# Bias added one head at a time, and the exponentials split by head, in the near steps of a relative-position attention kernel

## The chip, the cores and the metric

The kernel runs on the 8 cores of one Trainium2 chip. Each core computes the rows of 256 queries of the output. The metric is the device time of one launch, in microseconds (us), of the slowest core. Inside a core, five engines work side by side and wait for each other by semaphores: TensorE (PE in the profile, its weight loads PEld), VectorE (DVE), ScalarE (ACT), GpSimd (POOL) and SyncE (SP), which issues most DMAs.

## The reference

```python
xn = layernorm(x)                                   # x: (2048, 128)
q, k, v = heads(xn @ Wq), heads(xn @ Wk), heads(xn @ Wv)   # 16 heads of 64
scores = q @ k.T + position_bias                    # bias depends on key - query only, per head
attn = softmax(scores)                              # over 2048 keys
s = (attn @ v) @ Wo
g = silu(moe(xn))                                   # 8 experts, the top 2 of each token, relu, gates
return x + s * g
```

The position bias comes from a table of 32 buckets. Beyond a distance of 91 tokens it is one constant for each side, so it differs from key to key only near the diagonal.

## The kernel before, in words

A core holds the scores transposed: keys on the 128 partitions, queries along the free axis. Heads are taken in pairs (8 pairs, `NPAIR`); for each pair the 2048 keys are taken in 8 steps of 256 keys (two key tiles), so there are 64 steps. One step's scores for both heads and 256 queries are 128 x 1024 numbers in fp32, which is two PSUM banks, the tensor `ST`: the first head's 512 columns are one bank, the second head's the other. The key blocks are ordered so that only three of the eight steps touch keys near the core's own queries: step 0 (`NEXT`), step 1 (`PREV`) and step 4 (`OWN`). These are the near steps. In them VectorE adds to `ST` what the bias has beyond its constant: in step 0 and step 1 on 90 columns of each head (table `edge`), in step 4 on 256 and then 218 columns of each head (table `tab`). The constant part and minus the maximum of the row come in by one more TensorE product (`LIFT` x `MR`, L620).

What a step does, by engine:

- TensorE: the scores (L615: 12 products of 256 columns, then two at L620 of 512 columns), and between them the products of probabilities with values of three steps earlier (L643, 12 of them, `LAG` = 3), and the work that `TENSOR_STEPS` hangs on each step: the score maxima of the next pair (`max.0` to `max.7`, L672), its keys (`keys_first`, `keys_second`, L689), and the output product of the last pair (L707).
- VectorE, in the order that `VECTOR_STEPS` writes out: `near` (L1139), the maxima (an add of the bias at L1078 where the block is near, then a reduction at L1110), the low part of the keys (L1154), `heads.0` and `heads.1` (L1171, L1176: dividing by the sum and adding to `acc`).
- ScalarE: the exponentials of `ST` into `PR` (L867), then a rounded copy `PH` (L874), and the high part of keys (L879).
- GpSimd: `PL` = `PR` - `PH` (L423).

The waits that matter: the scores of the next step write to the same `ST`, so TensorE waits for the exponentials of the step before (`exp_done`); only the last pair has a second place for them. The exponentials of a near step wait for `near_done`. The work hung on the steps shares two places of two banks, `DB[0]` and `DB[1]`, used in turn in the order of `TWO_BANK_JOBS`; each of these jobs waits until the job two before it in that list has been read. Around step 4 the list is `max.4`, `max.5`, `out_first`, `max.6`, `max.7`, `keys_first.0`. So `max.6` (L672, in step 5) waits until VectorE has reduced `max.5`; `max.7` waits for VectorE's `heads.1`; `keys_first.0` (L689, in step 6) waits until VectorE has reduced `max.6`. The order on VectorE there is `max.4`, `near`, `max.5`, `heads.0`, `heads.1`, `max.6`, `max.7`, `combine`.

SyncE waits for `near_done` too, before it loads the tables for three pairs later.

Of the kernel before, what the change touches and what calls it, by code (L numbers as in the profile page):

```python
# [18 lines left out]
P = 128  # L19
# [6 lines left out]
NQ = QT * P  # L26
# [7 lines left out]
NEAR_STEPS = [KEY_ORDER.index(block) for block in (0, 1, STEPS - 1)]  # L34
OWN, NEXT, PREV = NEAR_STEPS

CH = 512
# [9 lines left out]
NEAR = SAT - 1  # L47
# [7 lines left out]
TR = 3  # L55
RP = 3
# [8 lines left out]
ACT = mybir.ActivationFunctionType  # L65
# [89 lines left out]
def raw(ap):  # L155

    return ap.bitcast(F32)


def build(nc, x, x_own_d, wqT, wkT, wvT, wo, emb, wr, br, w1, b1, w2, b2, diffs, far_rows, ident_c, out):  # L160
    vec = nc.dram_tensor("bias_by_distance", [H, VEC], F32, kind="Internal").ap()
    with ExitStack() as ctx:
# [32 lines left out]
        tab, edge = t_("tab", [P, TR, 2, WIN]), t_("edge", [P, TR, 2, 2, NEAR])  # L195
# [21 lines left out]
        PR = t_("PR", [P, RP, 2, 2, NQ])  # L217
# [38 lines left out]
        near_done, exp_done, hi_done, lo_done, lo2_done = (s_(n) for n in ("near_done", "exp_done", "hi_done", "lo_done", "lo2_done"))  # L256
# [12 lines left out]
        def wait_both(engine, pair, count):  # L269


            for r in range(2):
                engine.wait_ge(pair[r], count)
# [3 lines left out]
        def score_place(n):  # L277

            return DB[len(TWO_BANK_JOBS) % 2] if n > LAST_PAIR and (n - LAST_PAIR) % 2 else ST

        def wait_low_parts(engine, n, tile=1):

            engine.wait_ge(lo_done, 2 * min(n + 1, LAST_PAIR))
            if n >= LAST_PAIR:
                engine.wait_ge(lo2_done, 2 * (n - LAST_PAIR) + 1 + tile)
# [8 lines left out]
        with nc.Block() as block:  # L294
            @block.sync
            def _(sp):
                def load_first_layer(e):

                    if e >= WR:
                        sp.wait_ge(w1_split[e - WR], 1)  # L300
                    sp.dma_start(W1[:, e % WR, :], w1[:, e, :]).then_inc(w1_in[e % WR], 16)

                def load_second_layer(e):

                    if e >= WR:
                        sp.wait_ge(y_ready, share("down", e - WR) + 1)
                    sp.dma_start(W2[:, e % WR, :, :], w2[:, e, :, :]).then_inc(w_in[e % WR], 16)

                def load_tables(p):

                    first = 2 * p * VEC
                    done = tab_in[p % TR]
                    sp.dma_start(tab[:, p % TR, :, :], bass.AP(tensor=vec.tensor, offset=first,
                                                               ap=[[1, P], [VEC, 2], [1, WIN]])).then_inc(done, 16)
                    for h in range(2):
                        sp.dma_start(edge[:, p % TR, h, :, :],
                                     bass.AP(tensor=vec.tensor, offset=first + h * VEC + OFF_NEXT,
                                             ap=[[1, P], [OFF_PREV - OFF_NEXT, 2], [1, NEAR]])).then_inc(done, 16)

                def load_tokens(i):  # L320
                    sp.dma_start(xe[:, i * NT // 2:(i + 1) * NT // 2, :],
                                 x[i * S // 2:(i + 1) * S // 2, :].rearrange("(t p) d -> p t d", p=P)).then_inc(rest_in[i], 16)

                def store_bias():

                    sp.wait_ge(u_saved, 2)
                    sp.dma_start(vec, u_s).then_inc(vec_out, 16)

                def load_output_weights():


                    sp.wait_ge(a_ready, 2)
                    sp.dma_start(WO, wo).then_inc(vo_in, 16)

                def load_row(g):

                    sp.wait_ge(nm_ready, g + 1)
                    for t in range(QT):
                        sp.dma_start(raw(MR[ONE:ONE + 1, g % 2, t * P:(t + 1) * P]), raw(nm[:, t:t + 1])).then_inc(row_in, 16)

                def load_first_tables(p):
                    if p == 0:
                        sp.wait_ge(vec_out, 16)
                    load_tables(p)

                others = {"x": load_tokens, "w1": load_first_layer, "w2": load_second_layer, "tables": load_first_tables,
                          "store": lambda i: store_bias(), "row": load_row, "o": lambda i: load_output_weights()}
                for kind, i in LOAD_ORDER:
                    if kind in loads:
                        place, source, done = loads[kind]  # L350
                        sp.dma_start(place, source).then_inc(done, 16)
                    else:
                        others[kind](i)
                for g in range(NPAIR - 1):
                    if g + TR < NPAIR:
                        sp.wait_ge(near_done, (g + 1) * len(NEAR_STEPS))
                        load_tables(g + TR)
                    load_row(g + 1)
                sp.wait_ge(res_ready[0], 1)
                sp.dma_start(out[0:P, :], y[:, 0, :]).then_inc(out_done, 16)  # L360
                sp.wait_ge(out_done, 32)
# [386 lines left out]
            def _(act):  # L748
# [109 lines left out]

                def exponentials(n):
                    g, s = divmod(n, STEPS)  # L860
                    if s in NEAR_STEPS:
                        act.wait_ge(near_done, g * len(NEAR_STEPS) + sum(step <= s for step in NEAR_STEPS))
                    else:
                        wait_both(act, st_ready, n + 1)
                    if n >= RP:
                        wait_low_parts(act, n - RP)
                    nc.scalar.activation(PR[:, n % RP, :, :, :].rearrange("p i h q -> p h i q"),  # L867
                                         score_place(n)[:, :].rearrange("p (h i q) -> p h i q", i=2, h=2), ACT.Exp).then_inc(exp_done, 1)

                def high_parts(n):  # L870
                    if n >= RS:
# [15 lines left out]
                for n in range(NSTEP):  # L887
                    g, s = divmod(n, STEPS)
                    for kind, i in FIRST_OF_STEP[s]:
                        if g and exists(kind, i, g - 1):  # L890
                            high_keys(i, g - 1)
                    for kind, i in (SCALAR_STEPS if g else FIRST_SCALAR_STEPS)[s]:
                        if kind == "exp":
                            exponentials(n)
                        elif kind == "high":
                            high_parts(n)
                        elif kind == "ctx":
                            if g:
                                save_lower_ctx(g - 1)
                        elif kind in setup:  # L900
                            setup[kind](i)
                        elif exists(kind, i, g):
                            high_keys(i, g)
                    if s == STEPS - 2 and g + 1 < NPAIR:
                        load_second_row(g + 1)
                    if n == GATE_PAIRS[0] * STEPS - 1:
                        gate_of_output()
# [8 lines left out]
            def _(dve):  # L916
# [215 lines left out]
                def near(n):  # L1132
                    g, s = divmod(n, STEPS)
                    wait_both(dve, st_ready, n + 1)

                    view = score_place(n)[:, :].rearrange("p (h i q) -> p i h q", i=2, h=2)

                    def add_bias(part, table):
                        return nc.vector.tensor_tensor(part, part, table, ALU.add)  # L1139

                    if s == OWN:
                        add_bias(view[:, 0, :, :], tab[:, g % TR, :, 0:NQ])
                        last = add_bias(view[:, 1, :, 0:P + NEAR], tab[:, g % TR, :, P:2 * P + NEAR])
                    elif s == NEXT:
                        last = add_bias(view[:, 1, :, NQ - NEAR:NQ], edge[:, g % TR, :, 0, :])
                    else:
                        last = add_bias(view[:, 0, :, 0:NEAR], edge[:, g % TR, :, 1, :])
                    last.then_inc(near_done, 1)

                def low_keys(half, g):  # L1150
                    pair = g + 2 - half
# [48 lines left out]
                for n in range(NSTEP):  # L1200
                    g, s = divmod(n, STEPS)
# [28 lines left out]
                for t in range(QT):  # L1230
# [3 lines left out]
                    for h in range(2):  # L1234
                        last = nc.vector.scalar_tensor_tensor(out=acc[:, t, :], in0=heads[:, h, 0:D], scalar=rz[:, t, h:h + 1],  # L1235
                                                              in1=acc[:, t, :], op0=ALU.mult, op1=ALU.add)
# [78 lines left out]
```

## Time and profile before

| what | value |
| --- | --- |
| runs of the kernel before | 275.62 and 287.0 us, median 281.31 |
| the profiled execution's own time | 273.92 us |
| its span, slowest core (core 2) | 272.1 us; the others 270.3 to 271.9 |
| mean granted TensorE clock of the cores | 0.991 to 0.997 of full speed |
| start of the first step's scores, pair 0 | 64.8 us from the span's start |
| steps of pair 3 | from 140.7 to 166.2 us, then pair 4 |
| busy share: PE, DVE, ACT, POOL | 92%, 71%, 69%, 61% |

The span is the time from the first to the last instruction of the slowest core. About 65 us of it are the set-up (layer norm, projections, most of the experts), about 195 us the 64 steps, the rest the end. One pair of heads takes 25.4 us, and pairs 1 to 6 look the same.

### The profile page before, as it was taken

Reading aid. Unit: us, or ns where it says so; the run is one execution under the profiler, and the core shown is the slowest. Engines: PE = TensorE matmul, PEld = TensorE weight load, DVE = VectorE, ACT = ScalarE, POOL = GpSimd, SP = SyncE. Lnnn points to the kernel's source line nnn. Section 1 sums busy time; section 2 is a strip of 40 time slices with the busy share of each in tenths; the row PEclk is TensorE's granted clock in tenths of the full one; section 3 lists DMA queues with packets and bytes.
Section 4 is the critical chain, followed back from the end, with each engine's and each line's share of the span. In section 5 each row is a group of like instructions: output and inputs, shape, how many; then the busy total and the mean of one; then the engine's idle time right before and its main releaser. Section 6 shows DMA issues by size and latency. Waiting matters only on the chain.

```text
span 272.1 us, 6249 instructions; the slowest of 8 cores (270.3 to 272.1 us)
## 1 busy us (share of the span) xinstructions
PE 251.3 (92%) x2422; PEld 205.3 (75%) x2422; DVE 194.1 (71%) x379; ACT 187.7 (69%) x234; POOL 165.4 (61%) x147
## 2 busy tenths in 40 slices
PE   1897999989889999999999999999999999999992
PEld 0176789978668878887888778788878887877881
DVE  2669686995693679378968896795679378917754
ACT  2278575655767786788677687767786777779750
POOL 2149401123588867977797777779767977790001
PEclk9999799999999999999999999999999999999998
DMA  4998932350013003100300030012000000000000
GB/s 125 251 253 185 217 64 80 101 141 0 1 23 67 1 2 57 31 0 4 87 0 2 1 87 0 2 28 59 2 0 4 0 2 1 4 3 0 2 0 19
DMA packets 17548, 12.99 MB, mean 48 GB/s; under 512 B 10040, under 2 KB 14912, under 8 KB 17520
## 3 DMA queue, kind: packets, MB, share of 16 engines
q1 hardware_dynamic: 14688, 12.31, 19.5%
q10 hardware_dynamic: 2832, 0.29, 0.8%
q8 instruction: 19, 0.31, 0.5%
q14 instruction: 9, 0.07, 0.1%
HBM read 12.38 MB, written 0.20 MB: 46 GB/s over the span
## 4 chain that ended last, share of the span: by engine, by line
PE 69%; DVE 13%; ACT 7%; DMA 5%; issue 4%; ACTq 1%; SPq 0%; DVEq 0%
PE CT L643 24%; PE ST L615 15%; PE DB L689 7%; PE DB L672 5%; PE ST L620 4%; PE CT L559 3%; ACT PR L867 3%; DMA emb_s<-in_emb 3%; DVE mx L1110 3%; DMA W<-in_w 2%; DVE ST L1139 2%; DVE W1S L1154 2%; DVE K L1154 1%; ACT hT L816 1%; PE DB L444 1%
## 5 line engine op out<-in xcount | busy, mean ns | idle before, releaser
L423 POOL TENSOR_TENSOR PL<-PR,PH 128x512 fp32r<-128x512 f32 x112 | 142.3, 1298 | 39.4 <-ACT PH L874 38.7
L867 ACT ACTIVATE PR<-ST 128x1024 f32<-128x1024 f32 x60 | 61.6, 1027 | 40.3 <-DVE ST L1139 26.4
L1110 DVE TENSOR_REDUCE mx<-DB 128x4 f32<-128x1024 f32 x56 | 67.8, 1222 | 8.5 <-PE DB L672 7.3
L874 ACT ACTIVATE PH<-PR 128x1024 fp32r<-128x1024 f32 x64 | 67.9, 1060 | 6.3 <-ACT PR L867 0.4
L643 PE MATMUL CT<-PH,xh 64*128 64x512 f32 x256 | 51.0, 395 | 0.5 <-DVE ctx_s L1161 0.5
L643 PE MATMUL CT<-PH,xl 64*128 64x512 f32 x256 | 50.2, 389 | 0.0
L643 PE MATMUL CT<-PL,xh 64*128 64x512 f32 x256 | 50.1, 388 | 0.0
L615 PE MATMUL ST<-Qh,K 64*128 64x256 f32 x368 | 38.4, 287 | 1.9 <-ACT PR L867 1.4
L615 PEld LDWEIGHTS ST<-Qh,K 64*128 64x128 f32 x368 | 30.1, 184 | 9.2 <-ACT PR L867 6.2
L392 POOL TENSOR_TENSOR W1S<-W,W1S 128x512 fp32r<-128x512 f32 x6 | 7.8, 1297 | 38.0 <-ACT W1S L805 38.0
L1139 DVE TENSOR_TENSOR ST<-ST,edge 128x180 f32<-128x180 f32 x15 | 5.2, 350 | 32.4 <-PE ST L620 32.4
L643 PEld LDWEIGHTS CT<-PH,xl 64*128 64x128 f32 x256 | 24.0, 184 | 5.5
L643 PEld LDWEIGHTS CT<-PL,xh 64*128 64x128 f32 x256 | 24.1, 185 | 5.2
L643 PEld LDWEIGHTS CT<-PH,xh 64*128 64x128 f32 x256 | 24.0, 184 | 4.3 <-DVE ctx_s L1161 0.8
L620 PE MATMUL ST<-MR,LIFT 64*128 64x512 f32 x120 | 23.5, 388 | 0.0
L672 PE MATMUL DB<-K,Qh 64*128 64x512 f32 x80 | 16.4, 410 | 2.2 <-DVE W1S L1154 1.5
L615 PE MATMUL ST<-Ql,K 64*128 64x256 f32 x184 | 18.4, 278 | 0.0
L559 PEld LDWEIGHTS CT<-W,hT 128*128 128x128 f32 x128 | 15.2, 192 | 0.8 <-issue 0.4
L559 PE MATMUL CT<-W,hT 128*128 128x128 f32 x128 | 15.8, 276 | 0.0
L427 POOL TENSOR_TENSOR acc<-acc,y 128x128 f32<-128x128 f32 x1 | 0.5, 454 | 23.6 <-DVE acc L1235 23.6
L615 PEld LDWEIGHTS ST<-Ql,K 64*128 64x128 f32 x184 | 14.1, 185 | 0.0
L1197 DVE TENSOR_TENSOR PL<-PR,PH 128x512 fp32r<-128x512 f32 x16 | 10.3, 688 | 3.4 <-ACT PH L874 3.3
(208 smaller groups left out, 445.4 us busy)
## 6 DMA issues: line engine op xcount, KB each, us to landing
W<-in_w SPq DMA_DIRECT2D x16, 256.0 KB, 5.0
tab<-bias_by_distance SPq DMA_DIRECT2D x8, 384.0 KB, 4.0
edge<-bias_by_distance SPq DMA_DIRECT2D x16, 90.0 KB, 4.3
xe<-in_x SPq DMA_DIRECT2D x2, 512.0 KB, 6.9
PR<-in_wqT SPq DMA_DIRECT2D x1, 512.0 KB, 7.1
PR<-in_wkT SPq DMA_DIRECT2D x1, 512.0 KB, 8.5
PR<-in_wvT SPq DMA_DIRECT2D x1, 512.0 KB, 5.9
PR<-in_wo SPq DMA_DIRECT2D x1, 512.0 KB, 5.2
```

Source lines behind the costliest of these rows:

```text
L423: nc.gpsimd.tensor_tensor(PL[:, n % RS, :, h, :], PR[:, n % RP, :, h, :], raw(PH[:, n % RS, :, h, :]), ALU.subtract).then_inc(lo_done, 1)
L559: last = nc.tensor.matmul(YB[:, t * D:(t + 1) * D], hT[:, e % 2, j, t * P:(t + 1) * P], W2[:, e % WR, j, :], start=j == 0, stop=j == NJ - 1)
L615: nc.tensor.matmul(place[:, r * CH + i * NQ:r * CH + (i + 1) * NQ], keys[lane(r), tile], qs[lane(r), g, :], start=k == i == 0, stop=False, ...
L620: nc.tensor.matmul(place[:, r * CH:(r + 1) * CH], LIFT[lane(r), s, g:g + 1].to_broadcast([DK, P]), MR[lane(r), g % 2, :].unsqueeze(1).to_b ...
L643: last = nc.tensor.matmul(CT[:, r * CH:(r + 1) * CH], tokens_[lane(r), t, :], ps_[lane(r), :], start=t == k == 0, stop=t == NT - 1 and k == 2)
L672: nc.tensor.matmul(place[:, r * CH:(r + 1) * CH], Qh[lane(r), g + 1, t * P:(t + 1) * P], keys[lane(r), c % 2 * CH:(c % 2 + 1) * CH], start ...
L689: last = nc.tensor.matmul(place[:, c * CH:(c + 1) * CH], wk[lane(r), pair, :], xs[lane(r), cs], start=k == 0 and not second, stop=k == 2 a ...
L867: nc.scalar.activation(PR[:, n % RP, :, :, :].rearrange("p i h q -> p h i q"), score_place(n)[:, :].rearrange("p (h i q) -> p h i q", i=2, ...
L874: nc.scalar.activation(PH[:, n % RS, :, :, :], PR[:, n % RP, :, :, :], ACT.Copy).then_inc(hi_done, 1)
L1110: nc.vector.reduce_max(mx[:, :, t, 2 * c:2 * c + 2], place_of("max", j, g)[:, :].rearrange("p (h s k) -> p h s k", h=2, s=2), AX).then_inc ...
L1139: return nc.vector.tensor_tensor(part, part, table, ALU.add)
L1197: nc.vector.tensor_tensor(PL[:, n % RS, i, :, :], PR[:, n % RP, i, :, :], raw(PH[:, n % RS, i, :, :]), ALU.subtract).then_inc(lo2_done, 1)
```

## The change

VectorE's pass over the near columns is split by head, and `near_done` counts twice for each near step, once for each head. The exponentials of a near step become two instructions of 512 columns, each waiting for its own head; `exp_done` is given by the second. The wait for GpSimd (`wait_low_parts`) is written ahead of these waits. SyncE's count is doubled to match.

```diff
-                        sp.wait_ge(near_done, (g + 1) * len(NEAR_STEPS))
+                        sp.wait_ge(near_done, (g + 1) * 2 * len(NEAR_STEPS))
...
                 def exponentials(n):
                     g, s = divmod(n, STEPS)
+                    if n >= RP:
+                        wait_low_parts(act, n - RP)
                     if s in NEAR_STEPS:
-                        act.wait_ge(near_done, g * len(NEAR_STEPS) + sum(step <= s for step in NEAR_STEPS))
+                        for h in range(2):
+                            act.wait_ge(near_done, 2 * (g * len(NEAR_STEPS) + sum(step < s for step in NEAR_STEPS)) + h + 1)
+                            last = nc.scalar.activation(PR[:, n % RP, :, h, :], score_place(n)[:, h * CH:(h + 1) * CH].rearrange("p (i q) -> p i q", i=2), ACT.Exp)
                     else:
                         wait_both(act, st_ready, n + 1)
-                    if n >= RP:
-                        wait_low_parts(act, n - RP)
...
+                    last.then_inc(exp_done, 1)
...
-                    view = score_place(n)[:, :].rearrange("p (h i q) -> p i h q", i=2, h=2)
...
-                    if s == OWN:
-                        add_bias(view[:, 0, :, :], tab[:, g % TR, :, 0:NQ])
-                        last = add_bias(view[:, 1, :, 0:P + NEAR], tab[:, g % TR, :, P:2 * P + NEAR])
...
-                    last.then_inc(near_done, 1)
+                    for h in range(2):
+                        view = score_place(n)[:, h * CH:(h + 1) * CH].rearrange("p (i q) -> p i q", i=2)
+                        if s == OWN:
+                            add_bias(view[:, 0, :], tab[:, g % TR, h, 0:NQ])
+                            last = add_bias(view[:, 1, 0:P + NEAR], tab[:, g % TR, h, P:2 * P + NEAR])
+                        elif s == NEXT:
+                            last = add_bias(view[:, 1, NQ - NEAR:NQ], edge[:, g % TR, h, 0, :])
+                        else:
+                            last = add_bias(view[:, 0, 0:NEAR], edge[:, g % TR, h, 1, :])
+                        last.then_inc(near_done, 1)
```

How it moves VectorE's instructions around step 4 of a middle pair, first before. Here L1139 is `near`, L1078 and L1110 the maxima, L1171 and L1176 `heads`:

```order
L1110 TENSOR_REDUCE mx<-DB 128x2x2
L1139 TENSOR_TENSOR ST<-ST,tab 128x2x256
L1139 TENSOR_TENSOR ST<-ST,tab 128x2x218
L1078 TENSOR_TENSOR DB<-DB,tab 128x2x218
L1110 TENSOR_REDUCE mx<-DB 128x2x2
L1171 RECIPROCAL rz<-DB 128x2
```

And the same place now, where every line number behind L860 is 3 (on VectorE 1 to 3) higher:

```order
L1113 TENSOR_REDUCE mx<-DB 128x2x2
L1140 TENSOR_TENSOR ST<-ST,tab 128x256
L1140 TENSOR_TENSOR ST<-ST,tab 128x218
L1140 TENSOR_TENSOR ST<-ST,tab 128x256
L1140 TENSOR_TENSOR ST<-ST,tab 128x218
L1081 TENSOR_TENSOR DB<-DB,tab 128x2x218
L1113 TENSOR_REDUCE mx<-DB 128x2x2
L1174 RECIPROCAL rz<-DB 128x2
```

Two instructions over both heads became four over one head each; nothing else has moved.

ScalarE around the same step, with what each instruction waits for, before (L867 exponentials, L874 the rounded copy):

```order
L867 ACTIVATE PR<-ST 128x2x2x256 [waits lo_done,near_done]
L874 ACTIVATE PH<-PR 128x1024 [waits exp_done]
L867 ACTIVATE PR<-ST 128x2x2x256 [waits lo_done,st_ready1,st_ready0]
```

and now:

```order
L866 ACTIVATE PR<-ST 128x2x256 [waits near_done,lo_done]
L866 ACTIVATE PR<-ST 128x2x256 [waits near_done]
L877 ACTIVATE PH<-PR 128x1024 [waits exp_done]
L869 ACTIVATE PR<-ST 128x2x2x256 [waits st_ready1,st_ready0,lo_done]
```

The exponentials of the near step are two instructions, and only the first waits for GpSimd's `lo_done`. TensorE's and GpSimd's instructions are the same as before.

## Rows read from the trace of the kernel before

**Rows 1.** The page, part 1: busy time, share of the span, instructions.
```profile
PE 251.3 (92%) x2422; PEld 205.3 (75%) x2422; DVE 194.1 (71%) x379; ACT 187.7 (69%) x234; POOL 165.4 (61%) x147
```

**Rows 2.** Waits: engine, line, releaser: us in total, times, longest us.
```profile
PEld ST L615 <- ACT PR L867: 7.3, 17, 1.1
```

**Rows 3.** Chain of waits, steps 4 and 5 of pair 3: start us, us, what.
```profile
155.28 0.62 DVE ST L1139
...
155.93 1.03 ACT PR L867
...
157.00 0.97 PE ST L615 x12
```

**Rows 4.** VectorE in time order, pairs 3 and 4: start us, us, instruction.
```profile
154.67 1.22 DVE L1139 TENSOR_TENSOR ST<-ST,tab 128x512 f32<-128x512 f32 x2 [0.23 <-PE ST L620]
155.80 0.61 DVE L1078 TENSOR_TENSOR DB<-DB,tab 128x436 f32<-128x436 f32 x1
156.44 1.23 DVE L1110 TENSOR_REDUCE mx<-DB 128x4 f32<-128x1024 f32 x1
...
158.76 0.74 DVE L1176 SCALAR_TENSOR_TENSOR acc<-DB,rz,acc 128x128 f32<-128x128 f32 x2
159.53 2.35 DVE L1110 TENSOR_REDUCE mx<-DB 128x4 f32<-128x1024 f32 x2
...
167.32 0.35 DVE L1139 TENSOR_TENSOR ST<-ST,edge 128x180 f32<-128x180 f32 x1 [2.49 <-PE ST L620]
167.58 1.22 DVE L1154 TENSOR_TENSOR K<-DB,K 128x1024 fp32r<-128x1024 f32 x1
```

**Rows 5.** VectorE in time order, set-up: the same add on single heads.
```profile
46.86 0.25 DVE L1078 TENSOR_TENSOR DB<-DB,edge 128x90 f32<-128x90 f32 x1
...
48.86 0.39 DVE L1078 TENSOR_TENSOR DB<-DB,tab 128x218 f32<-128x218 f32 x1
...
52.95 0.42 DVE L1078 TENSOR_TENSOR CT<-CT,tab 128x256 f32<-128x256 f32 x1
```

**Rows 6.** ScalarE in time order, pairs 3 and 4.
```profile
150.12 0.60 ACT L885 ACTIVATE ctx_s<-CT 128x512 f32<-128x512 f32 x1 [0.27 <-PE CT L643]
150.62 1.05 ACT L874 ACTIVATE PH<-PR 128x1024 fp32r<-128x1024 f32 x1
...
167.71 1.03 ACT L867 ACTIVATE PR<-ST 128x1024 f32<-128x1024 f32 x1 [0.32 <-DVE ST L1139]
```

**Rows 7.** TensorE's weight loads in time order, steps 5 and 6 of pair 3.
```profile
159.55 0.19 PEld L672 LDWEIGHTS DB<-K,Qh 64*128 64x128 f32 x2 [0.17 <-DVE acc L1176]
...
160.81 0.19 PEld L689 LDWEIGHTS DB<-xTh,WKTh 64*128 64x128 f32 x2
```

**Rows 8.** TensorE's products in time order, steps 5 and 6 of pair 3.
```profile
157.00 0.50 PE L615 MATMUL ST<-Qh,W1S 64*128 64x256 f32 x4 [0.18 <-ACT PR L867]
...
158.05 0.39 PE L672 MATMUL DB<-K,Qh 64*128 64x512 f32 x2
158.28 0.39 PE L643 MATMUL CT<-PH,xh 64*128 64x512 f32 x2
...
159.64 0.41 PE L672 MATMUL DB<-K,Qh 64*128 64x512 f32 x2
159.89 0.40 PE L615 MATMUL ST<-Qh,W1S 64*128 64x256 f32 x4
...
160.82 0.49 PE L689 MATMUL DB<-xTh,WKTh 64*128 64x512 f32 x2
161.15 0.39 PE L689 MATMUL DB<-xTl,WKTh 64*128 64x512 f32 x2
```

**Rows 9.** VectorE in time order, pair 0, the maxima after its step 4.
```profile
80.36 2.35 DVE L1110 TENSOR_REDUCE mx<-DB 128x4 f32<-128x1024 f32 x2
```

**Rows 10.** TensorE's products in time order, pair 0, `keys_first.0`.
```profile
82.88 0.40 PE L689 MATMUL DB<-xTh,WKTh 64*128 64x512 f32 x2
83.12 0.39 PE L689 MATMUL DB<-xTl,WKTh 64*128 64x512 f32 x2
```

**Rows 11.** Chain of waits, end of the last pair.
```profile
260.40 5.48 PE CT L643 x47
```

More of the change, by code:

```diff
@@ L860, in exponentials @@
                     g, s = divmod(n, STEPS)
+                    if n >= RP:
+                        wait_low_parts(act, n - RP)
                     if s in NEAR_STEPS:
-                        act.wait_ge(near_done, g * len(NEAR_STEPS) + sum(step <= s for step in NEAR_STEPS))
+                        for h in range(2):
+                            act.wait_ge(near_done, 2 * (g * len(NEAR_STEPS) + sum(step < s for step in NEAR_STEPS)) + h + 1)
+                            last = nc.scalar.activation(PR[:, n % RP, :, h, :], score_place(n)[:, h * CH:(h + 1) * CH].rearrange("p (i q) -> p i q", i=2), ACT.Exp)
                     else:
                         wait_both(act, st_ready, n + 1)
-                    if n >= RP:
-                        wait_low_parts(act, n - RP)
-                    nc.scalar.activation(PR[:, n % RP, :, :, :].rearrange("p i h q -> p h i q"),
-                                         score_place(n)[:, :].rearrange("p (h i q) -> p h i q", i=2, h=2), ACT.Exp).then_inc(exp_done, 1)
+                        last = nc.scalar.activation(PR[:, n % RP, :, :, :].rearrange("p i h q -> p h i q"),
+                                                    score_place(n)[:, :].rearrange("p (h i q) -> p h i q", i=2, h=2), ACT.Exp)
+                    last.then_inc(exp_done, 1)
                 def high_parts(n):
@@ L1134, in near @@
                     wait_both(dve, st_ready, n + 1)
-                    view = score_place(n)[:, :].rearrange("p (h i q) -> p i h q", i=2, h=2)
                     def add_bias(part, table):
                         return nc.vector.tensor_tensor(part, part, table, ALU.add)
-                    if s == OWN:
-                        add_bias(view[:, 0, :, :], tab[:, g % TR, :, 0:NQ])
-                        last = add_bias(view[:, 1, :, 0:P + NEAR], tab[:, g % TR, :, P:2 * P + NEAR])
[L1144 to L1147, printed above, removed]
-                    last.then_inc(near_done, 1)
+                    for h in range(2):
[8 more added lines that the diff above has]
+                        last.then_inc(near_done, 1)
                 def low_keys(half, g):
```

## The prediction

> **What bounds the kernel now.** I began with the page: TensorE is busy 92% of the span, the others 61 to 71% [rows 1]. A change on VectorE and ScalarE can therefore only act through TensorE's waits. The table of waits says where those are: the weight load of the next step's scores waited for the exponentials 17 times, 7.3 us in all [rows 2]. This overstates the loss, since weight loads run ahead of products; the products themselves stand still for less. The chain of waits then shows which near step carries it. In each pair it passes once through VectorE's pass over `ST` and the exponentials behind it, in step 4, and comes back to TensorE at the scores of step 5 [rows 3]: the second half of the pass ends at 155.90, the exponentials run from 155.93 to 156.96, and the scores start at 157.00. There is another, smaller stand in step 0, with the exponentials from 167.71 to 168.74 [rows 6].
>
> The chain names only the last releaser. So I read VectorE and TensorE side by side after step 4. VectorE works without a pause from 154.67, where the pass starts, to the end of the maxima: `max.5` is reduced at 156.44 + 1.23 = 157.67, `heads.1` is done at 158.76 + 0.74 = 159.50, and the two reductions from 159.53 take 2.35 us, of one 1.23, so `max.6` is read at 160.76 [rows 4]. TensorE asks for each of these three. The load of `max.7` begins at 159.55, 0.05 after `heads.1`, and the row names that wait; the load of `keys_first.0` begins at 160.81, 0.05 after the reduction of `max.6` [rows 7]. That second load is late for its product: the product of `keys_first.0` takes 0.49, not 0.39, and the next group follows 0.33 later, where `max.6` was followed after 0.23 [rows 8]. So at step 6 TensorE is held by VectorE's queue already, whose start is the pass of step 4. The two ways to step 6, over the exponentials and over VectorE's queue, are equally long within 0.1 us. This decides the case.
>
> **The change, part by part.**
>
> *VectorE's pass in step 4.* Before: 128x512 then 128x436; they start at 154.67 and 155.28, and the next instruction at 155.80 [rows 3, 4]. So they hold the engine for 0.61 and 0.52, together 1.13. The single-head adds took 0.42 for 256 columns and 0.39 for 218 [rows 5]. Two adds without a link overlap by 0.09: the two L1139 take 1.22 together, and the next starts at 155.80, not 155.89 [rows 4]. That gives 0.33 and 0.30 for each head, 0.64 with rounding, and 1.28 for both. **The pass grows by 0.15 us.** The bounds: nothing, if all start-up hid behind the neighbour; and 2 x (0.42 + 0.39) - 1.13 = 0.49, if nothing overlapped. I take 0.15, since the overlap is read on this very line. The first head is ready 0.34 + 0.39 = 0.73 after the start, the second at 1.37.
>
> *The exponentials in step 4.* A 512-column ScalarE copy from PSUM took 0.60, and the next instruction started 0.50 after it [rows 6]. The first half runs from 0.76 to 1.36. The second waits for its bias: 1.37 + 0.03 = 1.40, and ends at 2.00. Before, the end was at 156.96 - 154.67 = 2.29. **The exponentials end 0.29 us earlier**, and the scores of step 5 can start at 156.71.
>
> *What TensorE makes of it.* From 157.00 everything shifts by -0.29 until the next wait. First, `max.6`: its product would start at 157.76 and, loads running 0.23 ahead, its load at 157.53. But `max.5` is now reduced at 157.67 + 0.15 = 157.82 and the load begins at 157.87. From rows 7 and 8, a load that has waited puts the next group 0.34 behind its own start (159.55 to 159.89, and 160.81 to 161.15). So the next group starts at 158.21, which was 158.28: 0.07 of the gain is left. Second, `max.7`: `heads.1` is done 0.15 later, so its load starts at 159.70 and the scores of step 6 at 160.04, which was 159.89: **0.15 late**. Third, `keys_first.0`: `max.6` is read at 160.91, the load starts at 160.96, and the next group at 161.30, which was 161.15: 0.15 late. From here to the next pair TensorE has no wait that the shift could vanish in: the stands in step 0 and at L1154 in step 3 are counted from TensorE's own instructions. So a middle pair is 0.15 us longer, pairs 1 to 6: 6 x 0.15 = 0.90.
>
> *Pair 0.* The two reductions end at 80.36 + 2.35 = 82.71 [rows 9]. The load behind them can start at 82.76, and 82.76 + 0.34 = 83.10, where the group stands at 83.12 [rows 10]. With 0.15 more it is 83.25: 0.13 late, though the exponentials there too end 0.29 earlier.
>
> *Pair 7.* Its scores have a second place, and TensorE runs without a stand through the last values, one piece of 5.48 us at the end of the chain [rows 11]. Nothing changes.
>
> *Steps 0 and 1.* Before: the pass 0.35, holding VectorE 0.26 [rows 4], the exponentials 1.03. Now the first head takes 0.25 [rows 5], then two exponentials back to back: 0.25 + 0.04 + 0.50 + 0.60 = 1.39 against 0.35 + 0.04 + 1.03 = 1.42. A gain of 0.03 at most in step 0, where TensorE waits; in step 1 it does not. VectorE is held 2 x 0.16 - 0.26 = 0.06 longer, covered by its wait for the product of `max.0`. If that cover were gone, it would cost the same 0.06. I count 0; its bounds are -0.03 and +0.11 for each pair, the latter if the two halves don't overlap (0.60 + 0.04 + 0.60 in place of 1.10 is +0.14).
>
> *The rest.* ScalarE issues 24 instructions more, each holding it some 0.07 (0.50 + 0.60 - 1.03): 1.7 us on an engine busy 69%, in gaps. Its queue behind the exponentials (the copy `PH`, and GpSimd behind it) starts earlier in step 4, and nothing waits for it there. The wait for GpSimd stands ahead of the others now; both have to be met as before, so it costs nothing. SyncE's table loads for three pairs ahead start 0.15 later. The maxima's last result, and the row DMAs that it starts, come 0.15 later, as TensorE does.
>
> **The sum:** 0.90 + 0.13 = +1.0 us. The profiled execution took 273.92 us, so it would take 274.9. The two shown runs are 275.62 and 287.0, with median 281.31; the profiled one is near the lower. I name **275.8 us**, the middle between 274.9 and 275.62 + 1.0 = 276.6.
>
> How a small-instruction rule would see it: the row shows the pass growing by some 0.07 for each added instruction. The Trainium skill (Perfetto Trace Analysis, Optimizing Scalar/DVE Operations) puts the per-instruction overhead of VectorE on PSUM at about 125 ns, and advises grouping where the engine is saturated. By it the pass would grow by 0.25 and the sum, an estimate from that page, would be +1.7 us.
>
> **The rivals.**
>
> *The gain of step 4 stays* (0.17). VectorE's 0.15 would be absorbed: for it speaks that `max.6` had slack before, and that TensorE's end times are modelled to no better than 0.1; against it, that rows 7 show the load 0.05 behind VectorE both times. TensorE's idle stretch before step 5 is 0.18 [rows 8] and the exponentials end 0.29 sooner, so 7 pairs give -1.3 to -2.0: I say 272.2. The same page of the Trainium skill has it so: it states that breaking up instructions may let work be completed sooner where Scalar and Vector are not saturated but cause bubbles elsewhere.
>
> *The two routes cancel* (0.20). The overlap of four short adds is better than read, the extra 0.05 or less: within 0.4 us of before, 274.0.
>
> *Slower by more* (0.15). The halves of the exponentials don't overlap, because the second has a wait of its own. Place: step 0, where TensorE stands for `exp_done`. Price: +0.11 a pair in pairs 1 to 6, 0.7, on top of 1.0: +1.7, 275.6 on the profiled scale. It decides as soon as the second half starts over 0.53 behind the first.
>
> **How the numbers follow.** My forecast (+0.6 to +1.4) has 0.48, the rivals 0.17, 0.20 and 0.15. A measurement of this kernel can tell about 2%, 5.6 us, from no change, and no case reaches that: within 2% gets 0.93. The rest is for effects that I don't see: 0.03 faster, 0.04 slower. The range must also hold what the runs differ by from each other, more than the change does: from 272.5, just above the first rival's time, to 283.0, which is the median 281.31 with the dearest case on it. The likeliest case has 274.5 to 277.
>
> **What would show it.** In the new trace: the four L1140 of step 4 hold VectorE 1.28; the second half of the exponentials ends 2.00 behind the start of the pass; the load of `max.6` waits for VectorE, which it did not; `keys_first.0` starts 6.3 us behind the start of the pass, not 6.15; a pair takes 25.55, not 25.4. The forecast is wrong if TensorE comes to step 6 earlier, measured from the scores of step 4, or if step 0's stand grows.

## The result, and the profile after

The changed kernel takes 277.62 us (median of 11 runs, 276.61 to 280.77), the kernel before, timed beside it, 275.55 us (median of 10 runs). The ratio is 1.0068, with a 95% interval from 1.0046 to 1.0089: **slower by 1.3 to 2.5 us**, where the sum said +1.0. Comparisons leave out executions in which cores of one die ran at a lower clock; the profiled execution of the changed kernel was one of the slower ones (280.77 us), because its core 6 reached the first scores only at 68.9 us, all others between 62.6 and 66.2. So I read it on cores 0 and 1, whose steps are like those of every other core.

The head and part 1 of the page after (it is of core 6):

```profile
span 278.8 us, 6305 instructions; the slowest of 8 cores (271.9 to 278.8 us)
...
PE 254.9 (91%) x2422; PEld 206.5 (74%) x2422; DVE 200.4 (72%) x411; ACT 190.0 (68%) x258; POOL 164.8 (59%) x147
```

Against [rows 1], VectorE has 32 instructions and 6.3 us of busy time more, ScalarE 24 and 2.3. A busy share of 72% for VectorE says no more than 71% did. What tells the story is the length of each step, from the start of its scores to the start of the next one's, worked out from TensorE's rows (us, core 1):

| kernel before, after | step 0 | 1 | 2 | 3 | 4 | 5 | 6 | 7 | pair |
| --- | --- | --- | --- | --- | --- | --- | --- | --- | --- |
| pair 2, before | 2.71 | 4.27 | 3.05 | 2.79 | 3.56 | 2.89 | 3.11 | 3.04 | 25.42 |
| pair 2, after | 2.99 | 4.31 | 3.04 | 2.76 | 3.28 | 3.31 | 3.08 | 3.03 | 25.80 |
| pair 3, before | 2.75 | 4.29 | 3.05 | 2.76 | 3.57 | 2.90 | 3.08 | 3.03 | 25.43 |
| pair 3, after | 2.76 | 4.28 | 3.05 | 2.79 | 3.27 | 3.31 | 3.10 | 3.03 | 25.59 |
| pair 6, before | 2.71 | 4.29 | 3.04 | 2.76 | 3.58 | 2.88 | 2.31 | 2.67 | 24.24 |
| pair 6, after | 2.74 | 4.27 | 3.05 | 2.79 | 3.26 | 3.32 | 2.33 | 3.40 | 25.16 |

Pairs 0 to 6 take 176.27 us before and 178.42 after, 2.15 more, and the last pair is the same. Step 4 is 0.30 shorter in every pair and step 5 is 0.42 longer; the two together are 0.11 to 0.14 longer in each pair and 0.88 us over the seven pairs. But two amounts stand where nothing was expected: step 7 of pair 6, +0.73, and step 0 of pair 2, +0.28. The last 0.26 are spread over the other steps, in pieces of up to 0.08.

**Steps 4 and 5.** VectorE in time order, core 0, pair 3 of the changed kernel, the rows that answer to [rows 4]:

```profile
154.94 1.35 DVE L1140 TENSOR_TENSOR ST<-ST,tab 128x256 f32<-128x256 f32 x4 [0.24 <-PE ST L620]
156.20 0.61 DVE L1081 TENSOR_TENSOR DB<-DB,tab 128x436 f32<-128x436 f32 x1
...
159.93 2.36 DVE L1113 TENSOR_REDUCE mx<-DB 128x4 f32<-128x1024 f32 x2
162.32 0.96 DVE L1121 TENSOR_TENSOR mxb<-mx,far 128x32 f32<-128x32 f32 x1
163.32 0.19 DVE L1124 TENSOR_REDUCE nm<-mxb 128x4 fp32r<-128x32 f32 x1
```

The four adds hold VectorE for 156.20 - 154.94 = 1.26, against 1.13 before. ScalarE's two halves of the exponentials end 155.76 + 1.16 - 154.94 = 1.98 behind the start of the pass, against 2.29 before:

```profile
155.76 1.16 ACT L866 ACTIVATE PR<-ST 128x512 f32<-128x512 f32 x2 [1.40 <-DVE ST L1140]
```

TensorE's weight loads there answer to [rows 7]. First the load of `max.6` before, then three loads after:

```profile
157.82 0.19 PEld L672 LDWEIGHTS DB<-K,Qh 64*128 64x128 f32 x2
```

```profile
158.12 0.19 PEld L672 LDWEIGHTS DB<-K,Qh 64*128 64x128 f32 x2 [0.26 <-DVE mx L1113]
...
159.95 0.19 PEld L672 LDWEIGHTS DB<-K,Qh 64*128 64x128 f32 x2 [0.38 <-DVE acc L1179]
...
161.21 0.19 PEld L689 LDWEIGHTS DB<-xTh,WKTh 64*128 64x128 f32 x2
```

Now `max.6` waits 0.26 for VectorE, which it did not, `max.7` waits 0.38 where it waited 0.17, and `keys_first.0` starts 161.21 - 154.94 = 6.27 behind the start of the pass, against 6.14.

**What was not expected** is in the second row from below of VectorE: the add of the bias constants to the maxima (`combine`, L1121, written `mxb<-mx,far`), 32 columns, takes 0.96 us. The same add before (core 2), then GpSimd around the same place before and after:

```profile
161.92 0.22 DVE L1118 TENSOR_TENSOR mxb<-mx,far 128x32 f32<-128x32 f32 x1
```
```profile
158.20 7.79 POOL L423 TENSOR_TENSOR PL<-PR,PH 128x512 fp32r<-128x512 f32 x6 [1.41 <-ACT PH L874]
```
```profile
158.17 5.04 POOL L423 TENSOR_TENSOR PL<-PR,PH 128x512 fp32r<-128x512 f32 x4 [1.12 <-ACT PH L877]
163.81 2.59 POOL L423 TENSOR_TENSOR PL<-PR,PH 128x512 fp32r<-128x512 f32 x2 [0.60 <-ACT PH L877]
```

GpSimd subtracts at 1.26 us each. Counted from the start of VectorE's pass it began at 3.53 before and at 3.23 after, since the exponentials ended sooner; the add was due at 7.25 before and at 7.38 after. Before, that was at the seam between GpSimd's third and fourth subtraction (158.20 + 3 x 1.26 = 161.98, the add from 161.92). After, it was 0.4 into the fourth, and the add ended at 163.28, 0.07 behind that subtraction's end at 158.17 + 5.04 = 163.21. It is 0.90 to 0.99 in pairs 1 to 6 of all eight cores, and 0.22 in pair 0. Below, this is the collision.

The kernel before stood close to the same collision. Of its 56 such adds, seven on each of eight cores, 54 took 0.21 or 0.22, and two, in pair 5 of cores 3 and 7, took 1.40. Core 3, VectorE and GpSimd:

```profile
211.52 1.40 DVE L1118 TENSOR_TENSOR mxb<-mx,far 128x32 f32<-128x32 f32 x1
```
```profile
207.79 5.05 POOL L423 TENSOR_TENSOR PL<-PR,PH 128x512 fp32r<-128x512 f32 x4 [1.25 <-ACT PH L874]
```

The add ended at 212.92, 0.08 behind GpSimd's 207.79 + 5.05 = 212.84, and on both cores step 0 of the pair behind it took 3.00, where it took 2.71 or 2.72 on the other six. So one such add costs TensorE time in a kernel without the change too.

**Who pays for it.** ScalarE waits for the row maxima that this add leads to, issues two DMAs, and only then takes the exponentials of step 7. The end of pair 6 on core 1, ScalarE and then TensorE, before:

```profile
237.80 1.27 ACTq L845 DMA_DIRECT2D MR<-nm  x2
239.19 1.03 ACT L867 ACTIVATE PR<-ST 128x1024 f32<-128x1024 f32 x1 [0.48 <-PE ST L620]
...
240.27 0.50 PE L615 MATMUL ST<-Qh,K 64*128 64x256 f32 x4
```

and after:

```profile
238.60 1.27 ACTq L845 DMA_DIRECT2D MR<-nm  x2
239.99 1.02 ACT L869 ACTIVATE PR<-ST 128x1024 f32<-128x1024 f32 x1 [1.21 <-issue]
...
241.06 0.50 PE L615 MATMUL ST<-Qh,K 64*128 64x256 f32 x4 [0.83 <-ACT PR L869]
```

TensorE stands 0.83 us for these exponentials. In pairs 1 to 5, step 6 holds `keys_first.0` as well and is 0.8 us longer, and the lateness mostly fits in; it comes out again in step 0 of pair 2, where ScalarE also has the gate's exponential to do (0.40 us).

### The profile page after: what moved, and what is told of

It is laid out like the page before. It is cut to its first block, busy times and chain, and to the rows that moved or that the text cites. A ratio compares the mean times of both kernels' runs of the same rounds, so it can differ in the third digit from the quotient of the medians.

```text
span 278.8 us, 6305 instructions; the slowest of 8 cores (271.9 to 278.8 us)
## 1 busy us (share of the span) xinstructions
PE 254.9 (91%) x2422; PEld 206.5 (74%) x2422; DVE 200.4 (72%) x411; ACT 190.0 (68%) x258; POOL 164.8 (59%) x147
## 4 chain that ended last, share of the span: by engine, by line
PE 53%; POOL 13%; ACT 10%; DVE 8%; DMA 6%; issue 5%; SPq 2%; ACTq 2%; POOLq 0%; DVEq 0%
PE CT L643 17%; POOL PL L423 12%; PE ST L615 9%; PE DB L672 4%; PE CT L559 4%; DMA PR<-in_wqT 4%; PE DB L689 4%; ACT PR L869 3%; PE ST L620 3%; ACT PH L877 3%; DMA W<-in_w 2%; PE DB L707 2%; ACTq L845 2%; ACT PR L866 2%; DVE mx L1113 2%
## 5 line engine op out<-in xcount | busy, mean ns | idle before, releaser
L869 ACT ACTIVATE PR<-ST 128x1024 f32<-128x1024 f32 x37 | 38.0, 1027 | 20.1 <-PE ST L620 15.1
L866 ACT ACTIVATE PR<-ST 128x512 f32<-128x512 f32 x46 | 25.5, 596 | 21.8 <-DVE ST L1140 21.8
L1140 DVE TENSOR_TENSOR ST<-ST,edge 128x90 f32<-128x90 f32 x30 | 6.2, 253 | 30.2 <-PE ST L620 30.2
L672 PE MATMUL DB<-K,Qh 64*128 64x512 f32 x80 | 17.0, 426 | 2.2 <-DVE W1S L1157 1.5
```

The lines of the kernel that those rows point to most:

```text
L672: nc.tensor.matmul(place[:, r * CH:(r + 1) * CH], Qh[lane(r), g + 1, t * P:(t + 1) * P], keys[lane(r), c % 2 * CH:(c % 2 + 1) * CH], start ...
L866: last = nc.scalar.activation(PR[:, n % RP, :, h, :], score_place(n)[:, h * CH:(h + 1) * CH].rearrange("p (i q) -> p i q", i=2), ACT.Exp)
L869: last = nc.scalar.activation(PR[:, n % RP, :, :, :].rearrange("p i h q -> p h i q"), score_place(n)[:, :].rearrange("p (h i q) -> p h i q ...
```

## The experiments

Theory A says that this collision, not the longer pass alone, makes the difference between +1.0 and +1.9. Rival B is that VectorE's longer queue and the many short instructions do. Rival C, for the two fillers further down, is that the add is slow by itself, wherever it falls. Each kernel was timed in five rounds beside the kernel before. The steps are from the profiles: "4+5" and "step 0" are those of the middle pairs of core 0 or 1, "pair 6, step 7" is from core 1 (core 0 has up to 0.14 more).

| kernel | ratio, 95% interval | 4+5 | step 0 | pair 6, step 7 | the add |
| --- | --- | --- | --- | --- | --- |
| before | 1 | 6.46 | 2.72 | 2.67 | 0.22 |
| changed | 1.0068 [1.0046, 1.0089] | 6.59 | 2.75 | 3.40 | 0.97 |
| `own_only` | 1.0089 [1.0059, 1.0119] | 6.59 | 2.83 | 3.39 | 0.98 |
| `edges_only` | 1.0007 [0.9986, 1.0029] | 6.50 | 2.76 | 2.60 | 0.22 |
| `dve_only` | 1.0072 [1.0045, 1.0099] | 6.63 | 2.86 | 2.61 | 0.22 |
| `exp_only` | 1.0047 [1.0026, 1.0068] | 6.57 | 2.88 | 2.58 | 0.28 |
| `after_noadd` | 1.0015 [0.9995, 1.0034] | 6.59 | 2.75 | 2.44 | none |
| `before_noadd` | 0.9998 [0.9971, 1.0026] | 6.46 | 2.72 | 2.42 | none |
| `after_sprow` | 1.0137 [1.0110, 1.0164] | 6.59 | 3.17 | 2.44 | 0.97 |
| `before_sprow` | 1.0005 [0.9983, 1.0026] | 6.46 | 2.72 | 2.41 | 0.22 |
| `after_filler` | 1.0101 [1.0060, 1.0141] | 6.59 | 2.78 | 3.38 | 0.65 |
| `before_filler` | 1.0146 [1.0102, 1.0191] | 6.47 | 3.00 | 3.84 | 1.08 |
| `after_noadd_order` | 1.0309 [1.0266, 1.0353] | 6.13 | 3.75 | 3.56 | none |
| `noadd_waits` | 1.0001 [0.9981, 1.0021] | 6.58 | 2.69 | 2.40 | none |

### Which part of the change

The four kernels of this part all keep the changed order of ScalarE's waits, with the wait for GpSimd first; what that costs is told further down.

`own_only`: steps 0 and 1 joint again, on both engines.

```diff
+                    if s != OWN:
+                        ...   # one add over both heads, near_done by 2
```

> Only step 4 is split by head, on VectorE and ScalarE; steps 0 and 1 stay joint. Theory A (the add of far to the maxima, two SBUF operands on VectorE, cannot run while a GpSimd subtraction runs; the split moves GpSimd 0.3 us earlier and VectorE 0.13 later there, so it now falls behind a start of GpSimd and takes 0.97 instead of 0.21): all of the slowdown is in step 4, so +1.6 to +2.0 us against the kernel before, the add at 0.9 to 1.0 us in pairs 1 to 6. Rival B (the 48 short instructions of the steps 0 and 1 and their halves of the exponentials cost the rest): +0.8 to +1.1 us, steps 4 and 5 together 6.58.

`edges_only`: the same with `s == OWN`, so that only steps 0 and 1 are split.

> Only steps 0 and 1 are split by head, step 4 stays joint. Theory A: nothing moves between VectorE and GpSimd around step 6, the add stays at 0.21 us, total within 0.3 us of the kernel before. Rival B: +0.8 to +1.0 us, step 0 at 2.8 or more in each pair.

Step 4 alone gives the whole slowdown, with the add at 0.96 to 0.99 in pairs 1 to 6; steps 0 and 1 alone give 1.0007 and an add of 0.22. Rival B's price for the short instructions falls. `own_only` comes out at +2.4 us, above the +2.0 that I expected at most: with steps 0 and 1 joint, step 0 is 2.83 and not 2.75, and step 1 of pair 6 is 4.46 and not 4.27. `edges_only` has step 4 at 3.63 instead of 3.57, although of its instructions only the order of the waits differs there. It also has a stand that I can't explain: in pair 3, on all eight cores, step 2 takes 3.40 instead of 3.05, since a reduction starts 0.49 us after its product, where it was 0.14 before, although VectorE is free.

`dve_only`: the passes split, the exponentials one instruction that waits for both heads.

> VectorE's passes are split by head in all near steps, the exponentials are one instruction that waits for both heads. Both theories of the queue: step 4 grows by 0.13, the queue of VectorE after it too, and steps 4 and 5 together stand at 6.58. Theory A: VectorE and GpSimd both start 0.13 later, so the add of far stays at 0.21, and the total is +0.9 to +1.1 us. Rival B (what is lost comes from VectorE being late alone): +1.6 us or more, with a late row in pair 6.

`exp_only`: the passes joint, the exponentials split.

> VectorE's passes are joint as before, the exponentials of near steps are two instructions, both behind the whole pass. The halves overlap: 1.09 to 1.10 us for both, so 0.07 more in steps 0 and 4 of each pair: +0.07 x 2 x 6 or so, +0.5 to +0.9 us, step 4 at 3.64. If the halves did not overlap, step 4 would be 3.75. Theory A: the add of far stays at 0.21 to 0.3.

The collision is absent in `dve_only` but for one pair, yet it costs 2 us, twice what I expected. Step 4 is 3.76, not 3.70, and step 0 is 2.86 where I had no change: without an early first half, the exponentials of step 0 come later too, and TensorE waits for them. So the split passes are paid for in steps 0 and 4 both, and the split exponentials do earn something. Not all of it is the split, as step 4 of `edges_only` is 0.06 longer by the order of the waits alone: 3.57 + 0.13 + 0.06 = 3.76. So the +2 us of `dve_only` don't speak against theory A, but theory A didn't foretell them either. The one pair with a collision fits theory A again. VectorE and GpSimd there:

```profile
212.49 1.36 DVE L1125 TENSOR_TENSOR mxb<-mx,far 128x32 f32<-128x32 f32 x1
```
```profile
208.74 5.05 POOL L423 TENSOR_TENSOR PL<-PR,PH 128x512 fp32r<-128x512 f32 x4 [1.39 <-ACT PH L881]
```

It ends at 213.85, 0.06 behind 208.74 + 5.05 = 213.79.

`exp_only` costs 1.3 us, above the 0.9 that I expected at most, and step 4 is 3.69 instead of 3.64. The halves do overlap: the two take 1.09. The rest is in the start. The chain of waits, in step 4 of that kernel:

```profile
156.86 0.62 DVE ST L1140
157.48 0.02 issue
157.50 0.02 ACTq L865
157.52 0.04 issue
157.57 1.09 ACT PR L866 x2
```

The exponentials start 157.57 - 157.48 = 0.09 behind the pass, where the kernel before had 0.03 (155.90 to 155.93). Between them stands a step of ScalarE's own queue, L865, the wait for `near_done`. I had written that the other order of waits costs nothing.

### The add, taken away

`after_noadd` and `before_noadd`: the row maxima are taken without the constant part of the bias, so that another amount is taken off the scores, the same for a whole row.

```diff
-                    link(nc.vector.tensor_tensor(mxb[:, :, :, :], mx[:, :, :, :],
...
-                    nc.vector.tensor_reduce(nm[:, :], mxb[:, :, :, :].rearrange("p h t s -> p (h t) s"), AX, ALU.max,
+                    nc.vector.tensor_reduce(nm[:, :], mx[:, :, :, :].rearrange("p h t s -> p (h t) s"), AX, ALU.max,
```

> The changed kernel without the add of far to the maxima (VectorE, L1121): the row's shift is then taken from the maxima without the constant part of the bias. Theory A: what the collision of the add cost is gone (0.6 to 0.7 us at the end of pair 6, 0.3 in pair 2, 0.05 to 0.1 at step 0 of the others, in all some 1.2 us); left is 0.12 us for each pair: +0.4 to +0.9 us against the kernel before. Rival B (VectorE's longer queue does it): the add itself is worth 0.25 us, so +1.5 to +1.7.

> The kernel before without the same add. It takes 0.21 us there, and only pair 6 stands for the row behind it: -0.3 to 0 us against the kernel before, by both theories. The difference to the changed kernel without the add is what the split costs alone: 0.8 us by theory A, 1.8 by rival B.

As theory A has it, step 7 of pair 6 falls from 3.40 to 2.44 and the ratio from 1.0068 to 1.0015, while steps 4 and 5 stay at 6.59; step 0 of pair 2 is back at 2.74. In the kernel before, the same edit takes 0.25 out of that step 7 (2.67 to 2.42), the add's own length, and nothing that can be measured out of the total.

### The add, moved against GpSimd

`after_filler` and `before_filler`: one more reduction of 128 PSUM columns into a scratch tile, ahead of that of `max.7` in pairs 1 to 6.

```diff
+                    if j == NCOUPLE - 1 and g:
+                        link(nc.vector.reduce_max(scrap[:, :, :], place_of("max", j, g)[:, :].rearrange("p (h s k) -> p h s k", h=2, s=2)[:, :, :, 0:32], AX))
```

> The changed kernel with one more small VectorE instruction in pairs 1 to 6, a reduction of 128 columns of PSUM into a scratch tile, linked ahead of the reduction of max.7. It makes the add of far start some 0.3 us later. Theory A (the add only waits for the end of the GpSimd subtraction that runs): the add starts later but ends at the same time, so it takes 0.6 to 0.7 instead of 0.97, and the total is the changed kernel's, +1.5 to +2.2 us against the kernel before. Rival C (the add is slow by itself, 0.97 however it lies, or the lateness adds up): the row comes 0.3 later and pair 6 and pair 2 stand longer: +2.3 to +2.8.

> The kernel before with the same extra instruction, no split. Theory A: the add of far, at 0.21 us before, now starts behind a start of GpSimd and takes 0.9 to 1.2 us; the row comes 1.0 to 1.3 later, pair 6 step 7 grows by 0.6 to 0.9, step 0 of the pairs behind by 0.05 to 0.35: +1.2 to +2.0 us although nothing of the split is there and TensorE's steps 4 and 5 stay at 3.57 and 2.89. Rival C: the add stays at 0.21 and the total is within 0.4 us of the kernel before plus what 0.3 us of lateness costs in pair 6: +0.3.

VectorE and GpSimd in pair 3 of `after_filler`:

```profile
161.45 0.64 DVE L1124 TENSOR_TENSOR mxb<-mx,far 128x32 f32<-128x32 f32 x1
```
```profile
156.98 5.03 POOL L424 TENSOR_TENSOR PL<-PR,PH 128x512 fp32r<-128x512 f32 x4 [1.10 <-ACT PH L878]
```

and of `before_filler`:

```profile
162.91 1.07 DVE L1121 TENSOR_TENSOR mxb<-mx,far 128x32 f32<-128x32 f32 x1
```
```profile
158.87 5.05 POOL L424 TENSOR_TENSOR PL<-PR,PH 128x512 fp32r<-128x512 f32 x4 [1.41 <-ACT PH L875]
```

In the changed kernel the add starts 0.3 later and is 0.33 shorter: it ends at 162.09, 0.08 behind GpSimd's 162.01, and the steps stay as they were: pairs 0 to 6 take 178.9 and 178.5 on cores 0 and 1, against 178.8 and 178.4. The total does not show that. It is 1.0101, +2.8 us, above what theory A gave and inside rival C's range, but it rests on four executions, and its interval, +1.6 to +3.9, holds both. In the kernel before, which has nothing of the split, 0.3 us more on VectorE turn the add from 0.22 to 1.08 (it ends at 163.98, GpSimd at 163.92), step 7 of pair 6 from 2.67 to 3.84 and the total by 1.46%, more than the change under study and twice what I expected at most. The row is 1.15 late there, and step 0 of each middle pair goes to 3.00, which is also what one add of 1.40 cost cores 3 and 7 of the kernel before. Rival C falls by the length of the add. This pair of runs shows the mechanism: what stretches the add is where it falls against GpSimd's instruction.

The Trainium skill states it (SBUF — State Buffer, SBUF: two separate sides): VectorE and GpSimd share one pair of SBUF ports, held for a whole instruction by whoever comes first, and a VectorE operation with two SBUF inputs needs it against a GpSimd operation that reads SBUF. The traces here agree: in each kernel whose add was long, it ended 0.06 to 0.08 behind a GpSimd subtraction. VectorE's adds with one input in PSUM don't show it: the one over 128x436 took 0.61 us in all 56 places of the changed kernel.

### Taking ScalarE out of the wait

`after_sprow` and `before_sprow`: SyncE issues the second head's row as well, behind the first.

```diff
+                    for t in range(QT):
+                        sp.dma_start(raw(MR[DK + ONE:DK + ONE + 1, (g + 1) % 2, t * P:(t + 1) * P]), raw(nm[:, QT + t:QT + t + 1])).then_inc(row_in, 16)
...
-                    if s == STEPS - 2 and g + 1 < NPAIR:
-                        load_second_row(g + 1)
```

> The changed kernel, with the second head's row DMAs issued by SyncE behind the first head's, so that ScalarE has no wait and no issue between steps 6 and 7. Theory A: the late add then holds nobody, ScalarE's exponentials of step 7 start on time: pair 6 step 7 from 3.4 to 2.5 us, pair 2 step 0 back to 2.75: 1.0 to 1.6 us faster than the changed kernel, so +0.3 to +0.9 against the kernel before. If the row's own landing holds the first scores of the next pair, step 0 grows instead and nothing is won.

> The kernel before with the same move of the row DMAs to SyncE. Only pair 6 step 7 gains (2.78 to 2.4): -0.2 to -0.5 us. If the later landing of the second row holds step 0, it is slower.

Step 7 of pair 6 is cured in both, 2.44 and 2.41. But the changed kernel gets slower, 1.0137 instead of 1.0068. The rows, issued one behind the other, land too late, which the expectation named as the other end:

```profile
162.04 1.12 SPq L339 DMA_DIRECT2D MR<-nm  x2
163.20 1.25 SPq L360 DMA_DIRECT2D MR<-nm  x2
```
```profile
PEld ST L622 <- DMA MR<-nm: 3.3, 6, 1.6
```

The first is SyncE's queue in pair 3 of `after_sprow`, the second a row of its table of waits: TensorE's weight loads wait 3.3 us for the rows, in six waits of up to 1.6. Step 0 of a middle pair goes from 2.75 to 3.17, and that of the last pair to 4.07. In the kernel before, the same edit takes 0.26 out of step 7 and puts 0.96 into step 0 of the last pair (2.41 to 3.37). By these steps it should be 0.7 slower; the total, 1.0005, has an interval of -0.5 to +0.7 us and shows no difference.

### The queue between heads.1 and max.6

`after_noadd_order`: `max.7` later, so that `keys_first.0` waits for `heads.1`.

```diff
-    "|out_first.0|out_second.0", "max.6||max.7", "keys_first.0||", "||keys_second.0")]
+    "|out_first.0|out_second.0", "max.6||", "keys_first.0|max.7|", "||keys_second.0")]
```

> The changed kernel without the add of far, and with max.7 behind the first half of the values of step 6 instead of ahead of step 6, so that keys_first.0 waits for heads.1 (0.15 late but 1.25 earlier than max.6). If VectorE's queue over heads.1 and max.6 is what ate the gain of step 4, steps 4 and 5 come down from 6.58 to 6.1 us, and steps 4 to 6 by 0.3 in all. What may eat it again: max.7 and with it the row comes 0.5 to 1 us later, and ScalarE waits for it ahead of the exponentials of step 7. So between -1.5 us (no new wait) and +2 us against the kernel before.

Steps 4 and 5 come to 6.13, as expected. Part of that is only moved, since the product of `max.7` now stands in step 6; but steps 4 to 6 together also fall, from 9.68 to 9.39. So VectorE's queue did hold TensorE there. The price is far above my upper end, 3.1%. VectorE and ScalarE in pair 3:

```profile
165.16 1.23 DVE L1113 TENSOR_REDUCE mx<-DB 128x4 f32<-128x1024 f32 x1 [1.55 <-PE DB L672]
```
```profile
168.16 1.02 ACT L869 ACTIVATE PR<-ST 128x1024 f32<-128x1024 f32 x1 [2.41 <-issue]
```

The reduction of `max.7` starts 7.8 us behind the start of the pass, where it started 6.1 behind it without this edit, and ScalarE sits 2.41 us for the row ahead of the exponentials of step 7. Step 7 pays 0.5 to 0.65 in pairs 1 to 6, and step 0 behind it 1.0 or more.

### The order of ScalarE's waits

`noadd_waits`: `after_noadd` with the wait for GpSimd behind the others, as it was.

```diff
-                    if n >= RP:
-                        wait_low_parts(act, n - RP)
                     if s in NEAR_STEPS:
                         for h in range(2):
                             act.wait_ge(near_done, ...)
+                            if n >= RP and h == 0:
+                                wait_low_parts(act, n - RP)
```

> The changed kernel without the add of far, and with ScalarE's wait for GpSimd back behind the wait for VectorE or TensorE, as in the kernel before; nothing else. Against the changed kernel without the add (ratio 1.0015). Theory D (the order of ScalarE's waits costs: the last wait in the code takes a place of its own in its queue, seen as an exponentials' idle time of 0.24 instead of 0.20 behind the scores, and as a start 0.11 instead of 0.03 behind VectorE's pass in the kernel with only the exponentials split): idle back to 0.20, step 0 some 0.03 to 0.08 shorter in pairs 1 to 6, total 0.2 to 0.5 us faster than without this edit, so -0.1 to +0.3 against the kernel before. Rival: the order of waits is nothing, steps as in the changed kernel without the add, +0.4.

The exponentials of an ordinary step, `after_noadd` and then `noadd_waits`, core 1:

```profile
150.38 1.03 ACT L869 ACTIVATE PR<-ST 128x1024 f32<-128x1024 f32 x1 [0.24 <-PE ST L620]
```
```profile
148.99 1.03 ACT L871 ACTIVATE PR<-ST 128x1024 f32<-128x1024 f32 x1 [0.18 <-PE ST L620]
```

The wait is 0.06 shorter, step 0 goes from 2.75 to 2.69 (the kernel before has 2.72), a pair from 25.59 to 25.50. The total's intervals overlap (1.0015 and 1.0001), so that the order of the waits costs is shown in the steps, not in the time. With it and without the add, the split stands level with the kernel before: 25.50 a pair against 25.43. No version beat the kernel before.

## Why the prediction was right or wrong

- **The pass in step 4** was to grow by 0.15 and grew by 0.13 (1.26 against 1.13). By the per-instruction overhead of the Trainium skill (Perfetto Trace Analysis, Optimizing Scalar/DVE Operations) it would have been 0.25, an estimate. The measured price of an added instruction is 0.065, and it decides; that the estimate's sum, +1.7, lies near the measured +1.9 is luck.
- **The exponentials of step 4**: their end was forecast 2.00 behind the start of the pass and came at 1.98, and step 4 is shorter by 0.30. Right, though their start came at 0.82 and not at 0.76, by the waits.
- **What TensorE makes of it** at `max.6`, `max.7` and `keys_first.0`: right in each, with loads 6.27 behind the pass where 6.3 was named. Steps 4 and 5 grew by 0.13 a pair where 0.15 was forecast; over seven pairs by 0.88 against 1.03. The rival in which the gain of step 4 stays is refuted, and `after_noadd_order` shows why: with `keys_first.0` off VectorE's queue, 0.29 comes back.
- **"Nothing waits for it there"**, of GpSimd starting earlier, is the step that failed. I looked for who waits for GpSimd's results, and not for what its running keeps others from. Together with the step that **the row DMAs come 0.15 later, as TensorE does**, it hid a term of about 1 us. The add took 0.97 instead of 0.22, so it ended 8.34 behind the start of the pass where it had ended at 7.47, 0.87 later and not 0.15. ScalarE's queue passed that on: 0.73 in step 7 of pair 6 and 0.28 in step 0 of pair 2. `own_only`, the two kernels without the add and the two fillers show it.
- **Pair 0** was right: +0.15 on core 1, 0.13 forecast. **Pair 7** is the same, as forecast.
- **Steps 0 and 1** at 0 were nearly right, with the bounds -0.03 and +0.11: step 0 grew by 0.02 in the ordinary pairs. The dearer rival, halves that don't overlap, fell: they take 1.07 to 1.09. But `exp_only` has step 0 at +0.16, so 0 was the balance of terms and not the absence of them. With the old order of waits (`noadd_waits`) step 0 is 2.69, against 2.72 in the kernel before with and without the add, and 0.03 is the gain that the sum gave as its bound.
- **The order of the waits**, costed at nothing, is worth some 0.06 in step 0. That was a second term put at nothing.
- **The number.** The named time, 275.8, was set between two readings of a base that stood on three executions. The base is 275.55, so +1.0 would have been 276.6. The measured 277.62 is 1.8 above what I named: 0.8 of that is the base, and 1.0 the missed term. That 277.62 lies inside the stated range, 272.5 to 283.0, says nothing for the mechanism, since the range was made that wide for the spread of the runs. The dearer rival's sum, +1.7 for halves that don't overlap, comes nearer to the measured +1.9 than mine, but by luck: the halves do overlap.

## What to carry to other kernels

Two engines that never wait for each other by a semaphore can still be coupled, and then a phase that happened to fit is a resource: ask of each shift not only who waits for the result, but what runs at the same moment as the short VectorE operations that read SBUF, those with two inputs there above all. When the path through one engine is shortened, work out the second path to the same place before counting the gain; here they were equal within 0.1 us, and cutting one while lengthening the other lost. Keep waits and DMA issues that hang on a late result out of the queue of the engine that feeds the path, but only if they don't start later for it: moved to SyncE here, they cured step 7 and cost more in step 0.

## What the hardware showed that I had not expected

- A VectorE add of 128x32 with both inputs in SBUF took 0.22 us when it started at a seam of GpSimd's instructions, and 0.28, 0.64, 0.97 or 1.07 when it started inside one. Where it started just before a seam and lost it, as in one pair of `dve_only` and on two cores of the kernel before, it took 1.36 and 1.40. Each time that it took over 0.25, it ended 0.06 to 0.08 behind a GpSimd instruction's end. The wait stands inside the recorded duration, so it counts as busy time of VectorE, and no row names GpSimd.
- The add is not the only instruction that did this. `ey<-ey` (128x128, one input in SBUF, plus 1.0) took 1.11 us in the kernel before and 0.22 in the changed one, where GpSimd paused; the reciprocal behind it, also from SBUF to SBUF, took 0.95 in both. Pair 3, core 2 before and core 0 after:

```profile
162.28 1.11 DVE L1188 TENSOR_SCALAR ey<-ey 128x128 f32<-128x128 f32 x1
163.42 0.95 DVE L1189 RECIPROCAL ey<-ey 128x128 f32<-128x128 f32 x1
```
```profile
163.42 0.22 DVE L1191 TENSOR_SCALAR ey<-ey 128x128 f32<-128x128 f32 x1
163.67 0.95 DVE L1192 RECIPROCAL ey<-ey 128x128 f32<-128x128 f32 x1
```

- The order in which an engine's waits are written shows: 0.18 against 0.24 us of idle time behind the same product. With the wait for GpSimd first and the exponentials split, they started 0.09 behind the pass, and 0.03 in the kernel before.
- The row DMAs, two issued behind two others in one queue, held TensorE's weight loads by up to 1.6 us. The same edit in the kernel before, whose rows are ready some 0.9 us sooner, left step 0 of the middle pairs at 2.72: how late a DMA may be issued depends on how late its data is.
